# A gated cross-attention and quantized feed-forward block: the heads of blocks 2 to 7 sixteen ticks later, the feed-forward at a lag behind its second block

## The chip, the cores and the metric

The kernel runs on one Trainium2 chip, on 8 cores. Every core runs the same program on its own two of the 16 batch entries and shares nothing with the others but the weights it reads. The metric is the device time of the slowest core in microseconds.

A core has TensorE (PE, matmuls), VectorE (DVE), ScalarE (ACT), GpSimd (POOL) and SyncE (SP, which here issues all transfers). Each works through its own list in order and meets the others at semaphores.

## The reference

Input x and context are (16, 512, 512), in float32. With `ln` a layer norm without weights:

```
x = x + tanh(g_xattn) * attention(ln(x), ctx, ctx)
x = x + tanh(g_ffn)   * ffn(ln(x))

attention: 16 heads of 32; w = softmax(q k^T / sqrt(32), only where |i - j| <= 128); w v
ffn:       h = relu(x w1^T + b1), 512 -> 2048; h and w2 rounded to a float of 4+3 bits
           out = h w2^T + b2, rounded to 5+10 bits
```

## The kernel before

**Tiles.** A core's 1024 rows are eight blocks of 128 rows (`BLOCKS`), four to a batch entry (`BLK`). A query row sees only keys within 128, so a block needs its own key block and its neighbours: two key blocks for the first and last of an entry (blocks 0, 3, 4, 7), three for the others (1, 2, 5, 6). `window` tells which.

**Precision.** Queries and keys are split into two float16 halves (`q_split`, `k_split`), transposed on TensorE in `m_bank`, copied by VectorE to `packed_q` or `packed_k` and spread by SyncE's copies into `queries` and `keys` (L357, L367); blocks 0 and 1 go partly by direct copies. The first feed-forward product is done in three passes of float32 halves (`w1_hi`, `w1_lo`, `xt_hi`, `xt_lo`, L768), the second in 8-bit floats (`hq`, `w2_q`, L783).

**A head.** TensorE makes the scores (L817) into one of two `s_bank`s; VectorE masks them and takes the row maximum (L614); four heads' maxima are transposed (L734) and written into spare rows of `queries`. Nine ticks after its scores, a head's transposed scores are made (L798), with the maximum already in them; ScalarE takes the exponential (L467) and GpSimd clears the corners outside the window (L431), for a unit of four heads at a time; TensorE multiplies with the values (L854) into `o_bank`. Row sums come in one of two ways: for the first `PE_SUMS` units by more products with a block of ones into `f_bank`, a ScalarE copy (L475) and a transposed pick (L827); for the others ScalarE takes a second exponential, of the masked scores, and its sum (L481).

**The end of a block.** `OUT_COPY_AT` ticks on, VectorE copies `o_bank`; it is transposed, divided and gated into `x1` (L636, L642), normed (L574 to L583, with a power on GpSimd, L421), transposed again at `XT_AT` (L745) and split (L505, L655).

**The feed-forward** runs for two blocks at once (`HALF`), as a pass of 32 steps: 24 with eight matmuls of 256 columns each for the first product, then 8 with four matmuls of 512 columns for the second. There are four passes. VectorE adds the bias (L592) and the residual (L650).

**Weights.** w1 comes in 16 pieces, staged four deep in `hq` and `y16`; ScalarE copies the high half (L487), GpSimd subtracts for the low one (L440). w2 comes in 16 pieces staged two deep in `y` (L384) and is cast to 8 bits on VectorE (L684).

**What sets the order.** All engines' lists are written by one loop over `CLOCK`, ticks from -30 on. Head h of block n has its scores at tick 16n + h, and everything else has a lag to that: `KT_AT`, `QT_AT`, `STATS1_AT` and so on are ahead of it, `ST_LAG` 9, `PV_LAG` 15, `OUT_AT` 32, `XT_AT` 37 behind. The feed-forward starts at `FFN_AT`, tick 57, a step a tick: passes at ticks 57, 89, 121 and 153, the last at 185. The heads end at tick 127. A tick has no length of its own: it orders each list, and the waits do the rest. The jobs that share `m_bank` stand in a sorted list, `jobs`, and each waits for the last one's reader. SyncE's list is ordered by the same ticks, among them the loads of x and context for blocks 4 to 7 at ticks 16 to 19 (`BULK_AT`, L371).

Of the kernel before, what the change touches and what calls it, by code (L numbers as in the profile page):

```python
# [42 lines left out]
PE_SUMS = 10  # L43
# [27 lines left out]
FFN_AT = HEADS * (HALF - 1) + XT_AT + 4  # L71
# [4 lines left out]
W2_AT, W2_STEP = FFN_AT - 8, 2  # L76
BULK_AT = 16
# [7 lines left out]

def key_due(t, at, blocks):

    return [n for n in range(blocks) if t == at + (2 if n == 1 else HEADS * n)]


def query_due(t, at, blocks):

    return [n for n in range(blocks) if t == at + HEADS * n + (7 if n == 1 else 0)]


def head(t, lag, blocks):

    s = t - lag
    return [(s // HEADS, s % HEADS, s)] if 0 <= s < HEADS * blocks else []
# [7 lines left out]
def flamingo_block(nc, x, ctx_in, g_xattn, g_ffn, w1t, b1t, w2t, b2, picks, out):  # L107
# [12 lines left out]
    def due(t, at):  # L120

        return [n for n in range(BLOCKS) if t == HEADS * n + at]

    def ffn1_done_at(s, f):

        return FFN_AT + FFN_SLOTS * s + (3 * DC * (f + 1) - 1) // FFN1_RATE

    def ffn2_done_at(n):

        return FFN_AT + FFN_SLOTS * (n // HALF) + FFN1_SLOTS + FFN2_SLOTS * (n % HALF + 1) - 1  # L130
# [8 lines left out]
    def sums_due(t, at):  # L139

        return [n for n in range(BLOCKS) if pe_groups(n) and t == HEADS * n + GRP * (pe_groups(n) - 1) + at]
# [5 lines left out]
    CLOCK = range(K_HI_AT, FFN_AT + FFN_SLOTS * HALVES + 4)  # L147

    with ExitStack() as stack:
# [157 lines left out]
        def w2_stage(k):  # L307
            return y[:, k % 2, :]
# [3 lines left out]
        for n in range(BLOCKS):  # L312
            jobs.append((HEADS * n + OUT_AT, 1, "out", n))
            jobs.append((HEADS * n + XT_AT, 1, "xT", n))
# [3 lines left out]
        jobs += [(GRP * u + NMAXT_LAG, 3, "nmaxT", u) for u in range(BLOCKS * GROUPS)]  # L318
# [75 lines left out]
        def _(pool):  # L394
# [17 lines left out]
            for t in CLOCK:  # L412
# [22 lines left out]
                for f in range(FT):  # L435
                    for part in range(2):
                        if t == W1_AT + W1_STEP * f + 1 + part:
# [4 lines left out]
                                                    ).then_inc(w1_lo_done, 1)  # L442

# [82 lines left out]
        def _(dve):  # L526
            for t in CLOCK:
# [153 lines left out]
                for k in range(W2_PIECES):  # L681
                    if t == W2_AT + W2_STEP * k:
                        dve.wait_ge(w2_landed[k % 2], 16 * (k // 2 + 1))
                        nc.vector.tensor_copy(w2_q[:, k, :], w2_stage(k), saturate=False).then_inc(w2_done, 1)  # L684

# [6 lines left out]
        def _(pe):  # L692
# [55 lines left out]
            def ffn(t, part):  # L748

                s, n = divmod(t - FFN_AT, FFN_SLOTS)  # L750
                if not 0 <= s < HALVES:
                    return
# [35 lines left out]
            for t in CLOCK:  # L788
# [30 lines left out]
                ffn(t, 0)  # L819
                m_bank_jobs(t, 1)  # L820
                ffn(t, 1)
# [74 lines left out]
```

## Time and profile before

| | us |
|---|---|
| runs before (3), median | 266.32 |
| lowest to highest | 265.16 to 269.22 |
| span of the profiled execution, slowest core (7) | 264.2 |
| spans of the eight cores in it | 255.7 to 264.2 |
| TensorE, VectorE, ScalarE, GpSimd busy | 238.8, 160.6, 156.2, 75.5 |

The profiled execution has no time of its own beside its span; the span runs from the first to the last instruction on the slowest core, and the runs' times include what lies around it. The median of the runs is 2.1 us above that span. Busy times are shares of one engine; engines work beside each other, so they do not add up to the span. PE rows are matmuls, PEld the weight loads that overlap them.

### The profile page before, as it was taken

The page shows a single profiled execution, that of the slowest core. Times are in us where ns is not written, and L with a number is a line of the kernel's source. Part 1 is how long each engine was busy: PE and PEld are TensorE (multiplying, and loading weights), DVE is VectorE, ACT ScalarE, POOL GpSimd, SP SyncE. Part 2 cuts the span into 40 slices and gives each one's busy share as a digit, 9 for nine tenths or more (in the row PEclk, how much of TensorE's full clock was granted, in tenths as well). Part 3 has the DMA queues.
Part 4 walks back from the last instruction along what each step waited for, and adds up shares of the span by engine and source line. Part 5 has one row for each costly group of instructions (what it writes and reads, how often), then busy time and mean ns, then how long its engine had stood idle before and what let it go on. Part 6 is the DMA issues. An engine that isn't in the chain of part 4 may idle for free.

```text
span 264.2 us, 6563 instructions; the slowest of 8 cores (255.7 to 264.2 us)
## 1 busy us (share of the span) xinstructions
PE 238.8 (90%) x2500; PEld 184.1 (70%) x2500; DVE 160.6 (61%) x496; ACT 156.2 (59%) x426; POOL 75.5 (29%) x118
## 2 busy tenths in 40 slices
PE   6509888798888999999999999999999999999993
PEld 5508645554545888888568888875588888599961
DVE  2627989689799568777998665468656204500013
ACT  2602777567996777885787788786676432033310
POOL 6104667547557433110321121104101100000000
PEclk9776999889997799999999999999999999999999
DMA  6982679802753543254013200000110000110002
GB/s 143 257 190 70 154 196 347 205 2 79 165 160 79 141 137 85 83 141 100 0 47 104 54 4 0 2 0 4 40 42 1 2 2 0 40 42 0 2 0 79
DMA packets 12239, 21.14 MB, mean 80 GB/s; under 512 B 2256, under 2 KB 2256, under 8 KB 12208
## 3 DMA queue, kind: packets, MB, share of 16 engines
q1 hardware_dynamic: 12208, 20.73, 28.8%
q8 instruction: 20, 0.33, 0.5%
q14 instruction: 11, 0.09, 0.1%
HBM read 13.38 MB, written 2.10 MB: 59 GB/s over the span
## 4 chain that ended last, share of the span: by engine, by line
PE 74%; DVE 12%; DMA 5%; ACT 4%; issue 3%; SPq 0%; POOL 0%; DVEq 0%; ACTq 0%
PE f_bank L768 35%; PE f_bank L783 10%; PE t_bank L798 7%; PE o_bank L854 7%; PE s_bank L817 5%; DVE masked L614 4%; DMA keys<-keys 3%; PE m_bank L745 3%; DMA ctx_sb<-in_ctx 2%; PE m_bank L716 2%; PE m_bank L734 2%; ACT probs_t L467 1%; DVE q_split L688 1%; PE f_bank L827 1%; PE f_bank L803 1%
## 5 line engine op out<-in xcount | busy, mean ns | idle before, releaser
L614 DVE CUSTOM_DVE_ANT_0 masked<-s_bank,mask 128x256 f32<-128x256 f32 (+1 forms) x128 | 61.4, 486 | 17.9 <-PE s_bank L817 16.6
L467 ACT ACTIVATE probs_t<-t_bank 128x256 f32<-128x256 f32 (+1 forms) x128 | 54.1, 434 | 11.9 <-PE o_bank L854 6.0
L456 ACT ACTIVATE hq<-f_bank,b_sb 128x256 fp8e4<-128x256 f32 x64 | 30.3, 474 | 47.8 <-PE f_bank L768 47.7
L431 POOL TENSOR_SCALAR_AFFINE_SELECT probs_t<-probs_t 128x512 f32<-128x512 f32 x48 | 30.8, 657 | 95.8 <-ACT probs_t L467 95.8
L481 ACT ACTIVATE masked<-masked,nbias 128x256 f32<-128x256 f32 (+1 forms) x88 | 49.1, 558 | 0.2 <-DVE nbias L614 0.2
L817 PE MATMUL s_bank<-keys,queries 96*128 96x256 f16 (+1 forms) x128 | 39.6, 311 | 10.1 <-DMA keys<-keys 6.6
L768 PE MATMUL f_bank<-xt_hi,w_hi 128*128 128x256 f32 x256 | 44.1, 295 | 0.0
L768 PE MATMUL f_bank<-xt_lo,w_hi 128*128 128x256 f32 x256 | 43.8, 294 | 0.0
L768 PE MATMUL f_bank<-xt_hi,w_lo 128*128 128x256 f32 x256 | 43.5, 292 | 0.0
L798 PE MATMUL t_bank<-queries,keys 128*128 128x128 f16 x320 | 40.5, 226 | 2.6 <-ACT probs_t L467 2.1
L798 PEld LDWEIGHTS t_bank<-queries,keys 128*128 128x128 f16 x320 | 19.5, 98 | 24.6 <-issue 14.7
L768 PEld LDWEIGHTS f_bank<-xt_hi,w_hi 128*128 128x128 f32 x256 | 35.9, 193 | 0.1
L768 PEld LDWEIGHTS f_bank<-xt_lo,w_hi 128*128 128x128 f32 x256 | 35.8, 193 | 0.2 <-issue 0.2
L854 PE MATMUL o_bank<-probs_t,ctx_sb 128*32 128x128 f32 x640 | 35.8, 292 | 0.0
L768 PEld LDWEIGHTS f_bank<-xt_hi,w_lo 128*128 128x128 f32 x256 | 35.4, 191 | 0.4 <-issue 0.4
L783 PE MATMUL f_bank<-w_q,hq 128*128 128x512 fp8e4 x128 | 31.1, 379 | 0.0
L597 DVE COPY queries<-m_bank 32x512 f16<-32x512 f16 x22 | 9.5, 430 | 24.7 <-PE m_bank L734 24.6
L592 DVE TENSOR_TENSOR y<-f_bank,b_q 128x512 f16<-128x512 f32 x8 | 5.5, 686 | 28.1 <-PE f_bank L783 28.0
L817 PEld LDWEIGHTS s_bank<-keys,queries 96*128 96x128 f16 x128 | 12.8, 100 | 12.2 <-issue 8.4
L440 POOL TENSOR_TENSOR w_lo<-hq,w_hi 128x256 fp32r<-128x256 f32 x24 | 18.8, 796 | 6.6 <-ACT w_hi L487 6.6
L783 PEld LDWEIGHTS f_bank<-w_q,hq 128*128 128x128 fp8e4 x128 | 12.3, 97 | 11.0
L854 PEld LDWEIGHTS o_bank<-probs_t,ctx_sb 128*32 128x32 f32 x640 | 13.4, 110 | 9.0 <-issue 4.4
(78 smaller groups left out, 288.0 us busy)
## 6 DMA issues: line engine op xcount, KB each, us to landing
y<-in_L_ffn_w SPq DMA_DIRECT2D x20, 256.0 KB, 2.8
hq<-in_L_ffn_w SPq DMA_DIRECT2D x12, 256.0 KB, 5.0
ctx_sb<-in_ctx SPq DMA_DIRECT2D x8, 256.0 KB, 6.5
x<-in_x SPq DMA_DIRECT2D x8, 256.0 KB, 6.4
out_y<-y SPq DMA_DIRECT2D x8, 256.0 KB, 2.0
queries<-packed_q SPq DMA_DIRECT2D x14, 128.0 KB, 2.3
keys<-packed_k SPq DMA_DIRECT2D x12, 128.0 KB, 2.3
queries<-packed_q SPq DMA_DIRECT2D x14, 64.0 KB, 2.4
```

Source lines behind the costliest of these rows:

```text
L431: nc.gpsimd.affine_select(out=corner, in_=corner, compare_op=ALU.is_ge, fill=0.0, base=0, pattern=[[0, GRP], [-1 if before else 1, P]], ch ...
L440: nc.gpsimd.tensor_tensor(w1_lo[w1_tile(f)][:, rows], w1_stage(f)[:, rows], w1_hi[w1_tile(f)][:, rows].bitcast(F32), ALU.subtract).then_in ...
L456: nc.scalar.activation(hq[:, f, s % 2, :], f_bank[(f + 1) % 2][:, 0:HALF * P], ACT.Relu, bias=b1_sb[:, f:f + 1], saturate=False).then_inc( ...
L467: nc.scalar.activation(probs_t[:, u % PROBS, h % GRP, 0:width * P], t_bank[m % 2][:, 0:width * P], ACT.Exp, scale=SCALE).then_inc(expt_don ...
L481: nc.scalar.activation(scaled, scaled, ACT.Exp, bias=nbias[:, m:m + 1], scale=-1.0, accum_out=sums[:, n, h:h + 1]).then_inc(exp_done, 1)
L597: nc.vector.tensor_copy(group_of(queries[ROWS:P, n % QUERIES], g), nmax_broadcast()).then_inc(nmax_rows, 1)
L614: nc.vector.tensor_tensor_reduce(masked[:, m % 3, 0:width * P], s_bank[m % 2][:, 0:width * P], mask[:, col:col + width * P], -SCALE, BIG, ...
L768: last = nc.tensor.matmul(f_bank[(f + 1) % 2][:, 0:HALF * P], w[:, i % DC, f * P:(f + 1) * P], xt[:, i % DC, s % 2].rearrange("p t c -> p ...
L783: last = nc.tensor.matmul(f_bank[(tb + 1) % 2][:], hq[:, f, s % 2, tb * P:(tb + 1) * P], w2_q[:, f, :], start=(f == 0), stop=(f == FT - 1))
L798: last = nc.tensor.matmul(t_bank[m % 2][:, j * P:(j + 1) * P], keys[:, lo + j, place(h), :], queries[:, n % QUERIES, place(h), :], start=T ...
L817: nc.tensor.matmul(s_bank[m % 2][:, 0:width * P], queries[0:ROWS, n % QUERIES, place(h), :], keys[0:ROWS, lo:lo + width, place(h), :], sta ...
L854: last = nc.tensor.matmul(dst[h4 * DH:(h4 + 1) * DH, g * P:(g + 1) * P], values, probs_t[:, u % PROBS, h4, j * P:(j + 1) * P], start=(step ...
```

## The change

Every lag is now taken from `first_clock(n)`: 16n for blocks 0 and 1, and 16n + 16 (`LEAD`) for blocks 2 to 7. Ticks 32 to 47 have no scores. The key preparation of block 2 stays where it was (block 1 needs it), that of blocks 3 to 7 moves with their heads.

The feed-forward is tied to its blocks: pass s starts 41 ticks (`FFN_LAG`) after the first clock of its second block, and its 32 steps are spread evenly to the start of the next pass. With these numbers the passes start at ticks 57, 105, 137 and 169 and end at 201. The first has 48 ticks for its 32 steps, so that of three ticks two have a step; the others have a step a tick.

`PE_SUMS` goes from 10 to 8: units 8 and 9, the first half of block 2, get their row sums from ScalarE's second exponential.

The casts of w2 go from VectorE to GpSimd, and from ticks 49 to 79 to ticks 57 to 87. The loads of x and context for blocks 4 to 7 go from ticks 16 to 19 to ticks 26 to 29.

```diff
--- before.py
+++ after.py
@@ -40,7 +40,7 @@
 QUERIES = 3
 K_DIRECT, Q_DIRECT = 2, 1
 PROBS = 2
-PE_SUMS = 10
+PE_SUMS = 8
 W1_STAGES = 4
 W2_PIECES = 16
 
@@ -68,13 +68,14 @@
 KT_AT = -24
 K_HI_AT, K_LO_AT = KT_AT - 6, KT_AT - 5
 
-FFN_AT = HEADS * (HALF - 1) + XT_AT + 4
+LEAD = 16
+FFN_LAG = XT_AT + 4
 FFN1_RATE, FFN2_RATE = 8, 4
 
 WARM_UP = {K_HI_AT: 7, QT_AT + 1: 3} | {t: 2 for t in range(11)}
 W1_AT, W1_STEP = 1, 4
-W2_AT, W2_STEP = FFN_AT - 8, 2
-BULK_AT = 16
+W2_LAG, W2_STEP = FFN_LAG, 2
+BULK_AT = 26
 
 
 def window(qb):
@@ -83,20 +84,25 @@
     return lo, hi - lo + 1, (lo - qb + 1) * P
 
 
+def first_clock(n):
+
+    return HEADS * n + (LEAD if n >= HALF else 0)
+
+
 def key_due(t, at, blocks):
 
-    return [n for n in range(blocks) if t == at + (2 if n == 1 else HEADS * n)]
+    return [n for n in range(blocks) if t == at + (2 if n == 1 else HEADS * n if n < HALF + 1 else first_clock(n))]
 
 
 def query_due(t, at, blocks):
 
-    return [n for n in range(blocks) if t == at + HEADS * n + (7 if n == 1 else 0)]
+    return [n for n in range(blocks) if t == at + first_clock(n) + (7 if n == 1 else 0)]
 
 
 def head(t, lag, blocks):
 
-    s = t - lag
-    return [(s // HEADS, s % HEADS, s)] if 0 <= s < HEADS * blocks else []
+    return [(n, t - lag - first_clock(n), HEADS * n + t - lag - first_clock(n)) for n in range(blocks)
+            if 0 <= t - lag - first_clock(n) < HEADS]
 
 
 def unit(t, lag, blocks):
@@ -119,15 +125,25 @@
 
     def due(t, at):
 
-        return [n for n in range(BLOCKS) if t == HEADS * n + at]
+        return [n for n in range(BLOCKS) if t == first_clock(n) + at]
+
+    def ffn_at(s, step):
+
+        base = first_clock(HALF * s + HALF - 1) + FFN_LAG
+        after = first_clock(HALF * s + 2 * HALF - 1) + FFN_LAG
+        return base + step * (after - base) // FFN_SLOTS
+
+    def ffn_step(t):
+
+        return [(s, step) for s in range(HALVES) for step in range(FFN_SLOTS) if t == ffn_at(s, step)]
 
     def ffn1_done_at(s, f):
 
-        return FFN_AT + FFN_SLOTS * s + (3 * DC * (f + 1) - 1) // FFN1_RATE
+        return ffn_at(s, (3 * DC * (f + 1) - 1) // FFN1_RATE)
 
     def ffn2_done_at(n):
 
-        return FFN_AT + FFN_SLOTS * (n // HALF) + FFN1_SLOTS + FFN2_SLOTS * (n % HALF + 1) - 1
+        return ffn_at(n // HALF, FFN1_SLOTS + FFN2_SLOTS * (n % HALF + 1) - 1)
 
     def sums_on_pe(u):
         return u < PE_SUMS
@@ -138,13 +154,14 @@
 
     def sums_due(t, at):
 
-        return [n for n in range(BLOCKS) if pe_groups(n) and t == HEADS * n + GRP * (pe_groups(n) - 1) + at]
+        return [n for n in range(BLOCKS) if pe_groups(n) and t == first_clock(n) + GRP * (pe_groups(n) - 1) + at]
 
     def rsums(n):
 
         return sum(1 + (0 < pe_groups(i) < GROUPS) for i in range(n + 1))
 
-    CLOCK = range(K_HI_AT, FFN_AT + FFN_SLOTS * HALVES + 4)
+    W2_AT = first_clock(HALF - 1) + W2_LAG
+    CLOCK = range(K_HI_AT, ffn_at(HALVES - 1, FFN_SLOTS) + 4)
 
     with ExitStack() as stack:
         def sb(name, shape, dt):
@@ -310,12 +327,12 @@
 
         jobs = []
         for n in range(BLOCKS):
-            jobs.append((HEADS * n + OUT_AT, 1, "out", n))
-            jobs.append((HEADS * n + XT_AT, 1, "xT", n))
+            jobs.append((first_clock(n) + OUT_AT, 1, "out", n))
+            jobs.append((first_clock(n) + XT_AT, 1, "xT", n))
         for t in CLOCK:
             jobs += [(t, 3, "kT", n) for n in key_due(t, KT_AT, BLOCKS)]
             jobs += [(t, 2, "qT", n) for n in query_due(t, QT_AT, BLOCKS)]
-        jobs += [(GRP * u + NMAXT_LAG, 3, "nmaxT", u) for u in range(BLOCKS * GROUPS)]
+        jobs += [(first_clock(u // GROUPS) + GRP * (u % GROUPS) + NMAXT_LAG, 3, "nmaxT", u) for u in range(BLOCKS * GROUPS)]
         jobs.sort()
 
         def split_bank(kind, n):
@@ -440,6 +457,11 @@
                             nc.gpsimd.tensor_tensor(w1_lo[w1_tile(f)][:, rows], w1_stage(f)[:, rows],
                                                     w1_hi[w1_tile(f)][:, rows].bitcast(F32), ALU.subtract
                                                     ).then_inc(w1_lo_done, 1)
+
+                for k in range(W2_PIECES):
+                    if t == W2_AT + W2_STEP * k:
+                        pool.wait_ge(w2_landed[k % 2], 16 * (k // 2 + 1))
+                        nc.gpsimd.tensor_copy(w2_q[:, k, :], w2_stage(k), saturate=False).then_inc(w2_done, 1)
 
         @block.scalar
         def _(act):
@@ -678,11 +700,6 @@
                                                        scalar=1 / SCALE, in1=nmax[:, u % 2, 0:GRP], op0=ALU.mult,
                                                        op1=ALU.subtract).then_inc(nmax_done, 1)
 
-                for k in range(W2_PIECES):
-                    if t == W2_AT + W2_STEP * k:
-                        dve.wait_ge(w2_landed[k % 2], 16 * (k // 2 + 1))
-                        nc.vector.tensor_copy(w2_q[:, k, :], w2_stage(k), saturate=False).then_inc(w2_done, 1)
-
                 for n in query_due(t, Q_LO_AT, BLOCKS):
                     dve.wait_ge(q_hi_done, n + 1)
                     nc.vector.tensor_tensor(q_split[:, n % 2, :, 1, :], by_head(norm1[:]),
@@ -745,11 +762,8 @@
                             last = nc.tensor.transpose(m_bank[:, c * P:(c + 1) * P], src[:, c * P:(c + 1) * P], ident[:])
                         last.then_inc(outT_done if kind == "out" else xT_done, 1)
 
-            def ffn(t, part):
-
-                s, n = divmod(t - FFN_AT, FFN_SLOTS)
-                if not 0 <= s < HALVES:
-                    return
+            def ffn(s, n, part):
+
                 if n < FFN1_SLOTS:
                     for k in range(part * FFN1_RATE // 2, (part + 1) * FFN1_RATE // 2):
                         f, i = divmod(n * FFN1_RATE + k, 3 * DC)
@@ -816,9 +830,11 @@
                         pe.wait_ge(max_done, m - 1)
                     nc.tensor.matmul(s_bank[m % 2][:, 0:width * P], queries[0:ROWS, n % QUERIES, place(h), :],
                                      keys[0:ROWS, lo:lo + width, place(h), :], start=True, stop=True).then_inc(scores_done, 1)
-                ffn(t, 0)
+                for s, step in ffn_step(t):
+                    ffn(s, step, 0)
                 m_bank_jobs(t, 1)
-                ffn(t, 1)
+                for s, step in ffn_step(t):
+                    ffn(s, step, 1)
                 m_bank_jobs(t, 2)
 
                 for n in sums_due(t, PV_LAG + 4):
```

## Rows read from the trace of the kernel before

**Rows 1.** The page's head, TensorE's busy time, the chain by engine.

```profile
span 264.2 us, 6563 instructions; the slowest of 8 cores (255.7 to 264.2 us)
...
PE 238.8 (90%) x2500; PEld 184.1 (70%) x2500; DVE 160.6 (61%) x496; ACT 156.2 (59%) x426; POOL 75.5 (29%) x118
...
PE 74%; DVE 12%; DMA 5%; ACT 4%; issue 3%; SPq 0%; POOL 0%; DVEq 0%; ACTq 0%
```

**Rows 2.** Stages: length; busy us of PE, PEld, DVE, ACT, POOL; clock, DMA share, GB/s.

```profile
20.70:34.70 14.00, 12.48 (x119) 10.03 (x122) 12.79 (x46) 6.95 (x17) 8.53 (x11) 0.88 0.45 118
34.70:48.90 14.20, 12.86 (x200) 7.96 (x204) 13.59 (x44) 10.88 (x26) 10.51 (x15) 1.00 0.94 274
48.90:73.40 24.50, 20.61 (x317) 12.69 (x308) 18.98 (x58) 17.98 (x44) 13.43 (x19) 0.93 0.41 102
73.40:86.40 13.00, 10.59 (x151) 6.88 (x150) 12.74 (x44) 10.53 (x33) 7.98 (x11) 0.83 0.37 111
86.40:137.40 51.00, 51.00 (x526) 39.87 (x524) 39.33 (x137) 37.82 (x122) 13.49 (x20) 0.98 0.35 94
137.40:189.90 52.50, 52.50 (x562) 40.60 (x561) 35.15 (x114) 40.25 (x116) 11.84 (x19) 1.00 0.10 27
189.90:230.20 40.30, 40.30 (x377) 32.31 (x376) 15.98 (x43) 17.19 (x50) 3.76 (x7) 1.00 0.03 9
230.20:260.20 30.00, 29.95 (x225) 25.88 (x223) 2.90 (x5) 7.60 (x16) 0.00 (x0) 1.00 0.07 26
```

**Rows 3.** VectorE's timeline: masks of heads 30, 31 and 32 (start, us).

```profile
47.91 0.55 DVE L614 CUSTOM_DVE_ANT_0 masked<-s_bank,mask 128x384 f32<-128x384 f32 x1
...
48.38 0.55 DVE L614 CUSTOM_DVE_ANT_0 masked<-s_bank,mask 128x384 f32<-128x384 f32 x1
...
51.34 0.56 DVE L614 CUSTOM_DVE_ANT_0 masked<-s_bank,mask 128x384 f32<-128x384 f32 x1 [2.19 <-PE s_bank L817]
```

**Rows 4.** The chain in time, last pass (start us, us, what).

```profile
230.20 23.03 PE f_bank L768 x192
253.23 6.94 PE f_bank L783 x32
```

**Rows 5.** Core 1, the first feed-forward pass, columns as rows 2.

```profile
79.00:128.90 49.90, 49.90 (x525) 38.99 (x524) 40.28 (x141) 38.27 (x123) 13.86 (x20) 1.00 0.35 97
```

**Rows 6.** TensorE's timeline, head 32's score; landing of the key copies (line 357).

```profile
50.98 0.32 PE L817 MATMUL s_bank<-keys,queries 96*128 96x384 f16 x1 [1.36 <-issue]
...
DMA to landing us min/median/max: 2.0/2.3/6.0
```

**Rows 7.** Groups of instructions: count, busy us, mean ns, idle before and releaser.

```profile
L467 ACT ACTIVATE probs_t<-t_bank 128x256 f32<-128x256 f32 (+1 forms) x128 | 54.1, 434 | 11.9 <-PE o_bank L854 6.0 <-PE f_bank L854 4.2 <-PE t_bank L798 1.2
L481 ACT ACTIVATE masked<-masked,nbias 128x256 f32<-128x256 f32 (+1 forms) x88 | 49.1, 558 | 0.2 <-DVE nbias L614 0.2
...
L431 POOL TENSOR_SCALAR_AFFINE_SELECT probs_t<-probs_t 128x512 f32<-128x512 f32 x48 | 30.8, 657 | 95.8 <-ACT probs_t L467 95.8
...
L481 ACT ACTIVATION_READ_ACCUMULATOR masked<-masked,nbias 128x1 f32 x88 | 17.6, 200 | 0.0
...
L688 DVE TENSOR_TENSOR q_split<-norm,q_split 128x512 f16<-128x512 f32 x8 | 7.6, 952 | 1.7 <-ACT q_split L499 1.7
...
L684 DVE CAST w_q<-y 128x512 fp8e4<-128x512 f32 x16 | 6.9, 432 | 0.0
...
L660 DVE BATCH_NORM_STATS2 stats<-x 128x6 f32<-128x512 f32 x8 | 5.5, 685 | 4.5 <-DMA x<-in_x 4.5
```

**Rows 8.** Timelines of VectorE and GpSimd around 78.5 us.

```profile
78.63 1.38 DVE L583 TENSOR_SCALAR norm<-x,aggr,rstd 128x512 f32<-128x512 f32 x1
...
78.35 1.38 POOL L416 TENSOR_TENSOR k_split<-ctx_sb,k_split 128x512 f16<-128x512 f32 x1
```

**Rows 9.** Transfers to landing of the page; SyncE's waits (total us, times, longest).

```profile
y<-in_L_ffn_w SPq DMA_DIRECT2D x20, 256.0 KB, 2.8
...
SPq L384 <- DVE w_q L684: 29.7, 11, 4.4
```

## The prediction

> **What bounds the kernel now.** I read the page's head and chain first. TensorE is busy for 238.8 of 264.2 us and makes 74% of the chain that ended last; VectorE makes 12% [rows 1]. An average over the span hides two regimes, so the next view is busy time by stage on the slowest core [rows 2]. The program has one clock of ticks, which orders each engine's list but does not itself take time. Head 0 is masked at 20.7 us, head 31 at 48.4 us, head 32 at 51.3 us [rows 3]; the feed-forward opens at 86.4 us (tick 57). From there to 230.2 us every stretch has TensorE at 100%, while VectorE has 39.3 of 51.0 us and 35.2 of 52.5 us, ScalarE 37.8 and 40.3 [rows 2]. Ahead of 86.4 us it is the other way: VectorE has 12.8 of 14.0, 13.6 of 14.2, 19.0 of 24.5 and 12.7 of 13.0 us. So before tick 57 VectorE (and its latencies) sets the pace, at 65.7 us for 57 ticks, and after it TensorE does. An attention head costs VectorE time before tick 57 and TensorE time behind it: moving a block across that line is the whole question.
>
> Three prices come from the TensorE side. The last feed-forward pass runs alone: 23.03 + 6.94 = 30.0 us [rows 4]. The second pass takes 52.5 us with 32 heads beside it, mostly of three key blocks: (52.5 - 30.0) / 32 = 0.70 us of TensorE a head, with the block's transposes in it. The first takes 51.0 us on this core and 49.9 us on core 1, whose clock was never lowered [rows 2, 5]: 0.62 us a head, since two of its blocks have two key blocks only.
>
> One stall stands out: head 32 comes 2.2 us late to VectorE [rows 3], and on TensorE its score had 1.36 us of idle with no engine to blame [rows 6]. It needs the keys of block 3, whose copies landed up to 6.0 us after issue against a median of 2.3 [rows 6]. The DMA share of 34.7 to 48.9 us is 0.94: the x and context loads issued at tick 16 are in the way.
>
> **The change part by part.** All sums are against this execution's span of 264.2 us on core 7; the median of the runs shown is 266.3 us, 2.1 above it, and I carry the difference over.
>
> *Ticks 0 to 31 (28.1 us now).* Heads of blocks 0 and 1 stay. Block 2's query preparation leaves ticks 4 to 13 and takes the place of block 3's at 20 to 29, so one preparation is gone from this stretch: four VectorE operations of 512 columns, by the rows of two of them 3 x 0.69 + 0.95 = 3.0 us, and block 3's key copy, about 0.7 us [rows 7]. VectorE is busy over 90% here, so most of 3.7 us shows; the first microseconds wait for TensorE, so I take 3.0. Head 31 is masked about 45.9 us.
>
> *The drain, ticks 32 to 47 (22 to 24.5 us now, with 16 heads).* No scores are issued. What is left is a chain for block 1: transposed scores and exponentials of heads 23 to 31, on ScalarE 9 x 0.42 (54.1 / 128), with about three weight casts, two splits and one row copy of about 0.6 us between them: 7.5 us; two selects of 0.66; then the last products, the sum's copy and its transposed picks, some 2.5 us [rows 7]. That is 11 us, of which one or so overlaps head 31: I take 10. Below it cannot go under ScalarE's 7.5, above not over the 24.5 us that the stretch takes with its 16 heads. The key copies of block 3 are issued in the drain, at tick 42, after the bulk loads of ticks 26 to 29 have had some 8 us, so the 2.2 us stall goes. Those loads are needed from tick 50, and SyncE issues block 2's query copies behind them at tick 30, wanted at 48: covered by the drain. Head 32 is then issued at about 56.
>
> *Ticks 48 to 56.* Nine masks at 0.47 us (start to start [rows 3]) make 4.3 us. Between them stand seven 512-column operations for block 1's output and norm and block 4's queries at about 0.69 us [rows 7] = 4.8 us, and small ones for some 1.6 us: 10.7 us. ScalarE gets block 2's row exponentials (0.56 + 0.20 us each), but no transposed scores before tick 57. The feed-forward opens at 56.0 + 10.8 = 66.8 us instead of 86.4: **-19.6 us**.
>
> *The first pass, ticks 57 to 104.* It has 48 ticks for its 32 steps, and the heads beside it grow by 16, block 2's, with three key blocks: 16 x 0.70 = 11.2 us on top of 49.9: 61.1 us of TensorE. The other engines: VectorE 48 ticks at 35.15 / 32 = 1.10 us, 53 us less the output arithmetic, about 51 (84%); ScalarE about the same. Now they are at 77%. Heads come at 1.27 us each instead of 1.6, in a pattern of two ticks with feed-forward and one without, and around a block's start VectorE needs over 1.3 us a tick. Two-deep score banks smooth one tick. I price these stalls at 2.0 us; the bounds are 0 (the second pass runs at its pure cost on both cores, though at 67%) and 8 us (a tick of 1.44 us, a little under the 1.5 us of ticks 48 to 56 now).
>
> *The clock.* From tick 41 to 57 TensorE has little but nine scores and two sets of transposes: 3 of 13 us. In this trace, granted clock fell to 0.83 in the stretch to 86.4 us after 10.6 of 13.0 us busy, and to 0.93 around the stall. The pass opened at half clock there and lost 51.0 - 49.9 = 1.1 us. I take 2.0 us (bounds 1.1, as now, and 3.4, as if three times as much of the pass ran so).
>
> *Row sums.* Units 8 and 9 lose 24 products and four picks on TensorE, in ticks 47 to 55 before, where it was not the bound; eight exponentials on ScalarE, 8 x (0.56 + 0.20) = 6.1 us by the rows and less as they overlap, fall into ticks 50 to 58, where its transposed exponentials are missing. Zero; without that cover at most those 6.1 us.
>
> *w2 casts.* VectorE loses 16 x 0.43 = 6.9 us, 4.5 of the casts from ahead of tick 57 (not counted again) and the rest from under TensorE. GpSimd gains 16 operations that no row prices: between a select of 512 columns, 0.66 us, and a two-input subtraction of 512 columns, 1.38 us [rows 7, 8]. With one input as the select has I take 0.8: 13 us over 38 us of ticks 57 to 87, where selects, splits and rstd need some 20. Zero on the path, but two things hang on it, below.
>
> From tick 105 on, TensorE's work is that of tick 89 before. Sum: -19.6 + (61.1 + 2.0 + 2.0 - 51.0 = 14.1) = -5.5 us, span 258.7, **time 260.8 us**.
>
> A price of its own for the shared memory port: the norm of a block took 1.38 us where a statistics pass over as many columns takes 0.69, and it stood beside a GpSimd subtraction that had started 0.28 us before it and lasted to within 0.3 us of its end [rows 7, 8]. The Trainium skill (SBUF — State Buffer, "SBUF: two separate sides") says that GpSimd and a VectorE operation in a two-port mode or with two SBUF inputs lock each other out for a whole instruction. This trace agrees for that pair. It speaks against casts on GpSimd; by it the first pass is dearer, which is the third rival.
>
> **The rivals.** *Same: the first pass is no longer TensorE's.* VectorE, ScalarE and the chains over GpSimd pace 48 shorter ticks. For it: at 84% with lumps, ahead of 86.4 us TensorE was 15% idle at 1.2 us a tick. Against: two of its three blocks have two key blocks. Stalls of 7 us instead of 2: 265.8 us.
>
> *Same or just faster: port blocking.* In ticks 57 to 87 some 15 VectorE operations (maxima, norms, splits) can meet a cast; at half a cast each, 0.4 us, plus the casts that wait in turn, 3 us reach TensorE through the masks: 263.8 us.
>
> *Slower: GpSimd waits for w2 with the selects behind it.* w2 has two stages. A cast frees a stage, SyncE issues (0.4), the transfer lands in 2.8 us, then the next cast: 4 us for two pieces, against four ticks of 1.27 = 5.1. SyncE's list has key and query copies of 2.4 us a set in between, and it waited for w2 up to 4.4 us at a time [rows 9]. If each piece holds GpSimd 0.9 us over its slack, 16 x 0.9 = 14 us, less the 2.0 already in the sum, delay the selects and so the products: 273 us. It decides from a mean wait of (5.5 + 5.3 + 2.0) / 16 = 0.8 us a piece past the slack. Against: VectorE never once idled for a w2 piece, and the select has three ticks until it is wanted.
>
> **How the numbers follow.** Forecast 0.58 (256.5 to 262.5 us), first rival 0.20, port 0.12, slower rival 0.10, of which about half passes 2%. 2% is 5.3 us and about what a measurement can tell from no change; the forecast lies right at that edge, so 0.46 of its 0.58 and a little of the port's give faster 0.48; slower 0.06; within 0.46. The range takes in the forecast's bounds and the first two rivals: 256.5 to 267.0.
>
> **What would show it.** Feed-forward's first product at 65 to 70 us on a core like 7; the first score of block 2 without DMA idle; TensorE at 100% to the end of the first pass, 61 to 66 us long; the second pass 52.5 us as now. Wrong would be: TensorE idle in the first pass behind VectorE's minimum or GpSimd's selects; GpSimd idle for a w2 transfer; a drain of over 13 us; a granted clock under 0.8 after the pass has opened.

## The result: slower by 1.4%, and the profile after

Over nine runs each, the changed kernel takes 269.99 us (269.23 to 273.03) and the kernel before 267.45 us (265.16 to 270.96). The ratio is 1.0144, with a 95% interval of 1.011 to 1.0177: slower clear of noise, by less than 2%. The forecast was 260.8 us with a range to 267.0. (Comparisons leave out disturbed runs, so a ratio can differ a little from the quotient of two medians.)

The page of the kernel after, its head, busy times and chain:

```profile
span 268.0 us, 6481 instructions; the slowest of 8 cores (263.1 to 268.0 us)
...
PE 237.7 (89%) x2448; PEld 181.7 (68%) x2448; DVE 158.3 (59%) x483; ACT 160.3 (60%) x439; POOL 84.2 (31%) x134
...
PE 73%; DVE 10%; ACT 6%; DMA 5%; issue 4%; POOL 1%; SPq 0%; DVEq 0%; ACTq 0%
```

Against [rows 1] nothing is strange here: every engine does about the same work, and the span is 3.8 us longer. The stages tell more. These are those of the slowest core, 1, with the columns of [rows 2]; the cuts are head 0, the end of head 31's mask, head 32, the feed-forward's opening and the ends of its four passes.

```profile
21.10:48.30 27.20, 24.05 (x299) 16.72 (x301) 23.22 (x83) 16.98 (x40) 17.76 (x24) 0.95 0.47 127
48.30:64.60 16.30, 12.77 (x255) 8.90 (x247) 10.05 (x20) 10.47 (x21) 12.11 (x17) 1.00 0.68 200
64.60:76.20 11.60, 7.12 (x30) 3.48 (x30) 10.81 (x32) 6.58 (x18) 5.72 (x8) 0.50 0.34 100
76.20:141.00 64.80, 62.25 (x672) 45.88 (x670) 49.53 (x173) 53.40 (x170) 26.92 (x42) 0.98 0.37 99
141.00:193.90 52.90, 52.90 (x564) 40.89 (x563) 36.71 (x119) 41.10 (x118) 12.13 (x19) 1.00 0.10 27
193.90:234.00 40.10, 40.10 (x376) 32.14 (x375) 15.82 (x42) 17.19 (x50) 3.64 (x6) 1.00 0.03 9
234.00:264.00 30.00, 29.99 (x225) 25.92 (x223) 2.89 (x4) 7.60 (x16) 0.00 (x0) 1.00 0.07 26
```

The feed-forward does open earlier, and its last three passes are nearly those of before. The second line is new: 16.3 us in which no head is scored and no engine is full, TensorE at 12.8, GpSimd at 12.1. In the fourth line the first pass takes 64.8 us.

Head 0 starts anywhere from 16 to 21 us into the span, by core and run, in both kernels. So I read the stages of all eight cores from VectorE's masks (the start of each head's mask), TensorE's first feed-forward product and, for the end of a pass, the start of VectorE's bias addition for its second block, and take the median. All runs of this study stand in one table, in us; "opens" counts from head 0. Behind the opening the cores of a run differ by little over a microsecond in a stage; ahead of it they differ by up to 3.5 us, the waits for head 32's keys among them (1.6 to 4.4 us from head 31 to 32 in the kernel before, 16.4 to 18.3 in the kernel after). The medians separate what the slowest core's total blurs.

| kernel | head 0 to 31 | head 31 to 32 | head 32 to opening | opens | first pass | ratio to before |
|---|---|---|---|---|---|---|
| before | 27.7 | 3.3 | 34.1 | 65.7 | 50.1 | 1 |
| after | 27.2 | 16.6 | 11.1 | 55.4 | 64.7 | 1.014 |
| e1_lead8 | 26.3 | 11.7 | 23.4 | 61.4 | 58.5 | 1.022 |
| e13_lead8b | 26.6 | 11.7 | 23.7 | 61.9 | 58.5 | 1.023 |
| e3_w1late | 27.2 | 17.1 | 11.1 | 55.3 | 65.0 | 1.019 |
| e4_k3early | 27.6 | 15.5 | 11.0 | 54.4 | 64.8 | 1.011 |
| e8_drain | 27.2 | 16.1 | 11.0 | 54.6 | 64.8 | 1.015 |
| e12_k3w1 | 27.5 | 14.5 | 11.0 | 53.0 | 64.6 | 1.011 |
| e9_fewsums | 27.1 | 16.7 | 11.1 | 54.9 | 65.3 | one run, sums incomplete |
| e10_warm | 27.0 | 17.9 | 10.7 | 56.0 | 64.4 | 1.017 |
| e5_lead0b | 27.8 | 1.4 | 33.6 | 62.8 | 50.0 | 0.986 |
| e6_bulk26 | 28.0 | 1.4 | 34.0 | 63.4 | 50.5 | 0.987 |
| e11_lead0b_dve | 27.8 | 1.4 | 33.7 | 63.1 | 49.9 | 0.989 |
| e7_delay | 26.9 | 16.4 | 14.9 | 58.5 | 65.6 | 1.038 |

So on the median core the opening comes 10.3 us earlier (forecast 19.6 on core 7) and the first pass is 14.6 us longer (forecast 14.1, of 51.0 on that core). The second pass went from 52.0 to 52.6 us. That is the loss. The opening's 10.3 us are not the delay's alone: the later loads by themselves give 2.3 of them (e6_bulk26 in the table), all parts but the delay 2.9 (e5_lead0b).

### The profile page after: what moved, and what is told of

The parts are those of the page before. It is cut to its first block, busy times and chain, and to the rows that moved or that the text cites. A ratio compares the mean times of both kernels' runs of the same rounds, so it can differ in the third digit from the quotient of the medians.

```text
span 268.0 us, 6481 instructions; the slowest of 8 cores (263.1 to 268.0 us)
## 1 busy us (share of the span) xinstructions
PE 237.7 (89%) x2448; PEld 181.7 (68%) x2448; DVE 158.3 (59%) x483; ACT 160.3 (60%) x439; POOL 84.2 (31%) x134
## 4 chain that ended last, share of the span: by engine, by line
PE 73%; DVE 10%; ACT 6%; DMA 5%; issue 4%; POOL 1%; SPq 0%; DVEq 0%; ACTq 0%
PE f_bank L782 33%; PE f_bank L797 9%; PE t_bank L812 8%; PE o_bank L870 7%; PE s_bank L831 6%; DMA keys<-keys 3%; PE m_bank L762 3%; DVE masked L636 2%; PE m_bank L733 2%; ACT probs_t L489 2%; DMA ctx_sb<-in_ctx 2%; PE m_bank L751 2%; PE f_bank L817 1%; DVE q_split L705 1%; DVE x L664 1%
## 5 line engine op out<-in xcount | busy, mean ns | idle before, releaser
L636 DVE CUSTOM_DVE_ANT_0 masked<-s_bank,mask 128x256 f32<-128x256 f32 (+1 forms) x128 | 61.6, 487 | 19.7 <-PE s_bank L831 17.9
L503 ACT ACTIVATE masked<-masked,nbias 128x384 f32<-128x384 f32 (+1 forms) x96 | 54.0, 562 | 6.5 <-DVE nbias L636 6.4
L870 PE MATMUL o_bank<-probs_t,ctx_sb 128*32 128x128 f32 x640 | 34.5, 283 | 0.0
L831 PEld LDWEIGHTS s_bank<-keys,queries 96*128 96x128 f16 x128 | 12.8, 100 | 18.4 <-DVE nbias L636 9.0
L619 DVE COPY queries<-m_bank 32x512 f16<-32x512 f16 x24 | 10.3, 430 | 24.3 <-PE m_bank L751 24.1
L457 POOL TENSOR_TENSOR w_lo<-hq,w_hi 128x256 fp32r<-128x256 f32 x24 | 18.3, 779 | 12.0 <-ACT w_hi L509 12.0
L797 PEld LDWEIGHTS f_bank<-w_q,hq 128*128 128x128 fp8e4 x128 | 12.3, 98 | 10.9
L503 ACT ACTIVATION_READ_ACCUMULATOR masked<-masked,nbias 128x1 f32 x96 | 19.1, 199 | 0.0
```

What stands on the lines that cost most here:

```text
L457: nc.gpsimd.tensor_tensor(w1_lo[w1_tile(f)][:, rows], w1_stage(f)[:, rows], w1_hi[w1_tile(f)][:, rows].bitcast(F32), ALU.subtract).then_in ...
L503: nc.scalar.activation(scaled, scaled, ACT.Exp, bias=nbias[:, m:m + 1], scale=-1.0, accum_out=sums[:, n, h:h + 1]).then_inc(exp_done, 1)
L619: nc.vector.tensor_copy(group_of(queries[ROWS:P, n % QUERIES], g), nmax_broadcast()).then_inc(nmax_rows, 1)
L636: nc.vector.tensor_tensor_reduce(masked[:, m % 3, 0:width * P], s_bank[m % 2][:, 0:width * P], mask[:, col:col + width * P], -SCALE, BIG, ...
L797: last = nc.tensor.matmul(f_bank[(tb + 1) % 2][:], hq[:, f, s % 2, tb * P:(tb + 1) * P], w2_q[:, f, :], start=(f == 0), stop=(f == FT - 1))
L831: nc.tensor.matmul(s_bank[m % 2][:, 0:width * P], queries[0:ROWS, n % QUERIES, place(h), :], keys[0:ROWS, lo:lo + width, place(h), :], sta ...
```

## The drain, read line by line

Core 1 of the kernel after, from head 31's mask to head 32's score; four timelines (VectorE, ScalarE and GpSimd, SyncE, TensorE), columns as [rows 3]:

```profile
47.78 0.56 DVE L636 CUSTOM_DVE_ANT_0 masked<-s_bank,mask 128x384 f32<-128x384 f32 x1
...
58.07 0.47 ACT L489 ACTIVATE probs_t<-t_bank 128x384 f32<-128x384 f32 x1
...
61.78 0.60 ACT L497 ACTIVATE hq<-f_bank 128x512 f32<-128x512 f32 x1 [2.20 <-PE f_bank L870]
...
58.10 0.69 DVE L561 COPY packed_k<-m_bank 128x1024 f16<-128x1024 f16 x1 [0.60 <-PE m_bank L733]
...
57.97 1.42 POOL L457 TENSOR_TENSOR w_lo<-hq,w_hi 128x256 fp32r<-128x256 f32 x2
59.34 1.09 POOL L448 TENSOR_SCALAR_AFFINE_SELECT probs_t<-probs_t 128x512 f32<-128x512 f32 x1
...
59.79 0.49 SPq L374 DMA_DIRECT2D keys<-packed_k  x1
...
62.43 0.27 PE L843 MATMUL f_bank<-ident,hq 128*128 128x4 f32 x1 [0.72 <-ACT hq L497]
...
64.25 0.32 PE L831 MATMUL s_bank<-keys,queries 96*128 96x384 f16 x1 [0.76 <-issue]
```

Head 31's exponential ends at 58.5 us, 10.8 after its mask; I had priced that part at 7.5, ScalarE's work alone, and ScalarE idled for 2.6 us in it, waiting for TensorE and VectorE. The last selects then stand behind two halves of a w1 piece (57.97, with 1.42 us) and begin at 59.34, the last products end at 61.7, sum copy and picks at 63.5: 4.9 us from the exponential's end, priced at 3.8. Head 32's mask begins 1.1 us after that, priced at nothing. With the microsecond I took off for overlap, and 0.3 lost in rounding, this makes the 6.8 us by which the drain was missed on this core (6.6 on the median core).

What head 32 waits for at the end, 0.76 us with no engine to blame, is the landing of block 3's key copies. VectorE had packed these keys only at 58.8 us, the copies went out from 59.79 on, four of them at 0.6 us each, and the last landed at 64.2. It is so on all eight cores: the picks end 15.7 us after head 31's mask on each, the last key copy lands 15.9 to 17.8 us after it, and the score follows within 0.1 us. Core 6 has the longest such wait:

```profile
63.07 0.34 PE L831 MATMUL s_bank<-keys,queries 96*128 96x384 f16 x1 [2.18 <-issue]
```

## The experiments

Theory D: the delay costs more than it returns, because the drain is long and cannot be filled. In its first form it also said that the drain would not shorten with fewer heads in it. Rivals: the other parts of the change (casts on GpSimd) cost the time; or the cost goes with the amount of attention moved.

**How much delay.** The one edit of e1_lead8:

```diff
-LEAD = 16
+LEAD = 8
```

> LEAD 8 instead of 16. Theory D (the drain is a latency chain of about 16.6 us from head 31 to head 32 that does not shorten with fewer heads in it; each head kept inside it is free): the feed-forward opens about where it does now (54 to 57 us after head 0), the first pass has 8 heads fewer beside it, -5.6 us: ratio to the kernel before about 0.995. Rival C (it is the amount of attention moved that costs; each moved head costs the same): halfway, ratio 1.007. Rival G (w2 casts on GpSimd cost it): unchanged, 1.014.

Measured: 1.0218 (1.014 to 1.0295). None of the three named this. Theory D's 0.995, with a drain that does not shorten, failed as the others did; G's 1.014 lies at the edge of the interval, and e5_lead0b below rules G out. The drain shrank to 11.7 us, but head 32 to the opening took 23.4 us, and the opening came only 4.3 us before that of the kernel before. One flaw of the run was that the last w2 cast and the product waiting for it stood on the same tick; e13_lead8b moves the casts:

```diff
-LEAD = 16
+LEAD = 8
-W2_LAG, W2_STEP = FFN_LAG, 2
+W2_LAG, W2_STEP = FFN_LAG - 8, 2
```

> LEAD 8 with the casts of w2 at ticks 49 to 79, since in run e1_lead8 the last cast and the product that waits for it fell on the same tick, 87. If that tie lengthened the first pass: 56 to 57.5 us instead of 58.5, ratio near halfway between 0.986 (LEAD 0) and 1.014 (LEAD 16), 0.998 to 1.004. If 8 ticks of delay cost as much as 16: 1.010 or more.

Measured: 1.023 (1.017 to 1.0289), first pass 58.5 us as without it, so that tie cost nothing. Eight ticks of delay are at least as bad as sixteen. The waits of TensorE in e13_lead8b (core 2, timeline from 60 us) show a kind that sixteen ticks did not have so thickly. From head 31 to the opening, waits for `m_bank` of over 0.2 us add up to 4.7 us on the median core, against 1.2 both in the kernel after and in e5_lead0b:

```profile
62.47 1.12 PE L762 MATMUL m_bank<-ident,out_t 128*128 128x128 f32 x4 [0.25 <-DVE queries L619]
64.77 1.03 PE L733 MATMUL m_bank<-ident,k_split 128*128 128x128 f16 x8 [1.18 <-DVE attn L658]
...
70.50 1.03 PE L733 MATMUL m_bank<-ident,q_split 128*128 128x128 f16 x8 [0.56 <-DVE queries L619]
73.27 1.11 PE L762 MATMUL m_bank<-ident,norm 128*128 128x128 f32 x4 [1.09 <-DVE packed_q L576]
```

Jobs on `m_bank` wait for the reader of the last: a block's key transposition for another block's output, a norm's for another's query copy. A delay of half a block puts the lags of the old block and the leads of the new one side by side. That this is why 8 is no better than 16 is my reading of these waits; no run takes it away.

**The parts without the delay.** `LEAD = 0` as the only edit (e2_lead0) gives no time: the first product with w2 would come at tick 81, the last cast of w2 at tick 87, behind selects that need products of later ticks, and the program would wait for itself. So e5_lead0b takes the casts to their old ticks as well:

```diff
-LEAD = 16
+LEAD = 0
-W2_LAG, W2_STEP = FFN_LAG, 2
+W2_LAG, W2_STEP = FFN_LAG - 8, 2
```

> The other three parts without the delay: LEAD 0, w2 casts on GpSimd at their old ticks 49 to 79, 8 units of PE sums, bulk loads at tick 26. If the delay carries the loss (heads moved under TensorE cost 14.6 us there and return 10.3): no drain, head 32 within 2 us of head 31, feed-forward open 61 to 63 us after head 0, first pass 50 us; ratio 0.985 to 0.995. If the other parts cost time (GpSimd's casts ahead of selects): 1.005 or more.

Measured: 0.9856 (0.9803 to 0.9909), 262.2 us. The delay turns a gain of 1.4% into a loss of 1.4% (the casts are eight ticks later with it, which cost nothing at `LEAD = 8`). It opens 62.8 us after head 0 and the first pass takes 50.0: the delay buys 7.4 us at the opening and pays 14.7 in the pass.

e6_bulk26 is the kernel before with one number changed:

```diff
-BULK_AT = 16
+BULK_AT = 26
```

> The kernel before with only the loads of x and context for blocks 4 to 7 at tick 26 instead of 16. If those loads hold back the key copies of block 3: head 32 follows head 31 after 1.7 us on every core instead of 1.7 to 6, feed-forward 1.5 to 3 us earlier on the median core, ratio 0.990 to 0.995. If the copies are late anyway: 1.000.

Measured: 0.9866 (0.9795 to 0.9937). Nearly the whole gain of e5_lead0b is this line, and the two intervals cannot tell the runs apart. The slowest landing of a key copy on core 7 fell from the 6.0 us of [rows 6] to 3.4, and head 32 follows head 31 after 1.4 us on every core (median 3.3 in the kernel before). There the last of block 3's key copies landed 1.2 to 3.8 us after head 31's mask; here it lands 1.4 us ahead of it. Core 7:

```profile
DMA to landing us min/median/max: 2.0/2.3/3.4
```

e11_lead0b_dve is e5_lead0b with the casts of w2 back on VectorE (L684 of the kernel before), their loop taken from GpSimd's list.

```diff
-                        pool.wait_ge(w2_landed[k % 2], 16 * (k // 2 + 1))
-                        nc.gpsimd.tensor_copy(w2_q[:, k, :], w2_stage(k), saturate=False).then_inc(w2_done, 1)
+                        dve.wait_ge(w2_landed[k % 2], 16 * (k // 2 + 1))
+                        nc.vector.tensor_copy(w2_q[:, k, :], w2_stage(k), saturate=False).then_inc(w2_done, 1)
```

> The kernel of run e5_lead0b (no delay, bulk loads at 26, 8 units of PE sums) with the casts of w2 back on VectorE, ticks 49 to 79. If the casts on GpSimd bring something by themselves: feed-forward opens 0.7 to 2 us later than in e5_lead0b (five casts of 0.43 us ahead of it on the engine that sets the pace), ratio 0.988 to 0.992. If moving them is worth nothing: 0.985 as e5_lead0b.

Measured: 0.9888 (0.9826 to 0.995), opening 0.3 us later. The ratio is that of the first forecast, the opening is not (0.7 to 2 us later), and the interval holds e5_lead0b's 0.9856 too. By the stages, the casts on GpSimd are worth no more than 0.3 us without a delay. They harm nothing either: no port blocking shows in the first pass, 50.0 against 49.9 us. This run also differs from e6_bulk26 by the row sums alone (`PE_SUMS` 8 against 10): the opening comes 0.3 us earlier and the pass is 0.6 us shorter, so units 8 and 9 on ScalarE cost nothing without the delay. With it they were not taken back.

**The delay with the casts on VectorE and the loads at tick 16.** e7_delay has both undone (the w2 loop as in e11_lead0b_dve, at ticks 49 to 79, and `BULK_AT = 16`) and keeps LEAD 16.

> The delay with the other parts undone as far as it can be: LEAD 16, w2 casts on VectorE at ticks 49 to 79, bulk loads at tick 16; 8 units of PE sums stay, since block 2's would meet the feed-forward in the same bank. If the delay carries the loss: drain 16 to 17 us, first pass 64 to 66 us, ratio 1.012 to 1.020. If GpSimd's casts made the first pass long: pass 61 to 62 us, ratio 1.002 to 1.006.

Measured: 1.0384 (1.0308 to 1.046): worse than the change itself. The drain is 16.4 us, so nothing in it came from the other parts. Head 32 to the opening is 14.9 us instead of 11.1. VectorE's timeline (core 4):

```profile
61.08 0.75 DVE L659 SCALAR_TENSOR_TENSOR x<-attn,tg,x 128x512 f32<-128x512 f32 x1
64.95 0.43 DVE L701 CAST w_q<-y 128x512 fp8e4<-128x512 f32 x1 [3.12 <-DMA y<-in_L_ffn_w]
```

The first cast waits 3.12 us for its piece, with the masks behind it in the list; seven of the eight cores have such waits, 2.0 to 3.5 us in all. So with this delay the move to GpSimd, and to later ticks, does seem to guard something: a late piece there holds nobody that is urgent. On core 1 of the kernel after, GpSimd waited 2.0 us for a piece once, ahead of the opening, and no wait of TensorE on GpSimd shows in its first pass. The run undoes two things at once; the waits speak for the casts, and no run separates them from the loads.

**What fills the drain.** e3_w1late moves half of w1:

```diff
-W1_AT, W1_STEP = 1, 4
+W1_LATE = 8
+def w1_at(f):
+    return 1 + 4 * f if f < W1_LATE else 48 + 2 * (f - W1_LATE)
```

The loads, copies and subtractions of w1 then go by `w1_at(f)` (these lines are left out here).

> The changed kernel with the copies and subtractions of w1 pieces 8 to 15 at ticks 48 to 62 instead of 33 to 61: GpSimd, 6.0 of 6 us busy in the drain, and ScalarE lose about 5 us of work there. If GpSimd's queue paces the drain (selects behind w1's low halves), head 31 to head 32 falls from 16.7 to about 12 us and the ratio to 1.000; if the in-order chain over TensorE, VectorE and ScalarE does, the drain stays over 15 us and the ratio at 1.012.

Measured: 1.0185 (1.0125 to 1.0246), drain 17.1 us. With the keys where they are, GpSimd's queue does not pace it. Nor did the w1 load that stood ahead of the key copies in SyncE's list: here none does, the copies went out 0.5 us sooner, and they landed no sooner (16.2 to 17.7 us after head 31's mask). e4_k3early:

```diff
-    ... HEADS * n if n < HALF + 1 else first_clock(n))]
+    ... HEADS * n if n < HALF + 2 else first_clock(n))]
```

> The changed kernel with the keys of block 3 prepared at their old ticks (18 to 26) and not in the drain. If head 32 waits for their copies and for the 1.3 us of GpSimd and 0.6 us of ScalarE they take in the drain, the drain falls by 1.5 to 2.5 us, with 1 us more in ticks 16 to 31: ratio about 1.010. If not, 1.014 to 1.018.

Measured: 1.0113 (1.008 to 1.0147), drain 15.5, 0.4 us more ahead of it, opening 1.0 us earlier. The drain fell by 1.1 us where 1.5 to 2.5 were forecast; the ratio is as said. e8_drain has both edits and moves block 0's norm and its transposition 7 ticks on (its entry in `jobs` as well, left out here):

```diff
+XT0_LATER = 7
-        return [n for n in range(BLOCKS) if t == first_clock(n) + at]
+        return [n for n in range(BLOCKS) if t == first_clock(n) + at + (XT0_LATER if n == 0 and at in (NORM2_AT, XT_AT) else 0)]
```

> The changed kernel with three things out of the drain's way together: keys of block 3 at their old ticks, w1 pieces 8 to 15 at ticks 48 to 62, and block 0's norm and its transposition 7 ticks later. Each of the first two alone moved the drain by -1.1 and +0.5 us. If they hid one another (late copies behind late selects), and the order of TensorE's list at tick 37 held up the last heads: drain 12 to 13 us instead of 16.6, ratio 1.000 to 1.004. If ScalarE's exponentials and copies alone fill it: drain over 14.5, ratio 1.009 or more.

Measured: 1.015 (1.0092 to 1.0208), drain 16.1: over 14.5, as the second theory had it, but not for its reason. The postponed transposition was itself put badly, ahead of block 3's query transposition, which waited 1.42 us for its reader, and the last products stood behind that. e12_k3w1 drops that third edit:

> The changed kernel with block 3's keys at their old ticks and w1 pieces 8 to 15 at ticks 48 to 62, and block 0's norm where it was. Alone they gave drains of 15.5 and 17.1 us (16.6 without either). If late key copies and late selects hid one another: drain 13.5 to 14.5 us, ratio 1.003 to 1.009. If the chain is held elsewhere too (ScalarE's exponentials waiting for products, the sums' copy and picks): 15 us or more, ratio 1.010 or more.

Measured: 1.0114 (1.0064 to 1.0164), drain 14.5 us. Two edits that gave -1.1 and +0.5 alone give -2.1 together, since each had hidden the other. The feed-forward opens 1.4 us earlier than in e4_k3early, yet the ratio is the same and above the 1.003 to 1.009 forecast: the slowest core's time does not show that difference. The drain's end on core 4 of e12_k3w1 (GpSimd's last selects, and the stage from head 31's mask to head 32's):

```profile
56.77 1.36 POOL L452 TENSOR_SCALAR_AFFINE_SELECT probs_t<-probs_t 128x512 f32<-128x512 f32 x2 [0.77 <-ACT probs_t L493]
...
47.10:61.20 14.10, 12.27 (x249) 8.77 (x246) 8.15 (x20) 7.77 (x16) 5.85 (x9) 1.00 0.74 201
```

The selects now follow the exponential. TensorE is busy for 12.3 of 14.1 us, with one gap over 0.4 us (0.7, for the sums' copy): products with values and with ones, transposed scores, block transposes and picks. Its own list is close to the length of the drain, and that I had not counted at all.

e9_fewsums takes some of that work away. It leaves out two of three key blocks in the row sums of block 1, whose output is then not the reference's (the first line is shown; the second ends the shorter sums):

```diff
-                    for dst in (o_bank, f_bank[n % 2]) if sums_on_pe(u) else (o_bank,):
+                    for dst in (o_bank, f_bank[n % 2]) if sums_on_pe(u) and (step == 0 or u < GROUPS) else (o_bank,):
```

> The changed kernel with block 1's products with the block of ones made for the first key block only (two of three steps left out, so block 1's row sums are not the reference's): 8 steps of four products, 0.22 us each, 1.8 us of TensorE less, nearly all in the drain. Theory P (the drain is TensorE's own list, 13.4 of 16.6 us busy, with both kinds of product 0.66 us a step): drain 14.5 to 15.3 us. Rival L (latency through selects, exponentials and the sums' copy and picks, which stay): 16.2 us or more.

Measured once: drain 16.7 us on the median core, no change; the rival holds. The picks end 15.5 to 16.0 us after head 31's mask (15.7 in the kernel after), and head 32 follows the landing of the key copies here too. With the late keys and selects in place, TensorE's list is not what decides. Whether it decides once they are gone, as in e12_k3w1, was not tried; 12.3 of 14.1 us says that little could be left.

**The clock.** e10_warm:

```diff
+                if first_clock(HALF) <= t < first_clock(HALF) + ST_LAG:
+                    if t == first_clock(HALF):
+                        pe.wait_ge(expt_done, HEADS * HALF)
+                    for _ in range(3):
+                        nc.tensor.matmul(t_bank[0][:, 0:P], ident[:], ident[:], start=True, stop=True)
```

> The changed kernel with three more 128x128 products of the identity in each of ticks 48 to 56, into a bank that is read by nobody then. If half clock at the opening is what the first pass costs over its 61.1 us: granted clock 1.00 through ticks 48 to 60, first pass 61.5 to 63 us instead of 64.7, ratio 1.006 to 1.010; ticks 48 to 56 stay at 11 us since VectorE sets them. If the pass loses its time to waits: 64 us or more and 1.013.

Measured: 1.0165 (1.0082 to 1.0247). Core 4, the stretch from head 32 to the opening, and the first pass:

```profile
63.50:74.20 10.70, 9.11 (x78) 7.81 (x76) 10.42 (x30) 6.49 (x17) 5.74 (x8) 1.00 0.46 117
74.20:138.60 64.40, 61.02 (x668) 44.61 (x665) 49.54 (x174) 53.26 (x169) 28.00 (x42) 1.00 0.37 100
```

The granted clock is 1.00 where the kernel after had 0.50 on core 1, and head 32 to the opening is 0.4 us shorter, yet the pass takes 64.4 us instead of 64.7. The half clock had reached 1.2 to 3.9 us into the pass in the kernel after, by core, and the pass was 64.0 to 65.3 us long there, longest where it reached furthest; here it is 64.2 to 64.6. TensorE now idles for 3.4 of 64.4 us, where it idled for 2.5 of 64.8 on core 1 of the kernel after: at full clock part of the gain is waited away. Waits on TensorE there (who waits, for whom, total us, times, longest):

```profile
PE t_bank L812 <- ACT probs_t L489: 2.1, 5, 0.7
PE s_bank L837 <- DVE nbias L636: 0.8, 2, 0.7
```

## Why the prediction was wrong, by its own steps

- *The sign.* The change is slower by 1.1 to 1.8%; faster by 2% was forecast. The side is that of the slower rival, its mechanism (GpSimd held by w2) is not what happened.
- *The drain, the step that failed.* Taken at 10 us, measured 16.6 on the median core, within the wide bounds (7.5 to 24.5). The opening was missed by 9.3 us (-10.3 for -19.6), and, with rounding, the drain makes 6.6 of them, ticks 0 to 31 make 2.5 and ticks 48 to 56 0.3. I priced one engine's chain, ScalarE's, and took one microsecond off for overlap. Left out were ScalarE's waits in it, the selects behind w1 halves, and the key copies of block 3. I wrote that the bulk loads were past them by tick 42, and they were, but on core 1 VectorE had packed these keys only at 58.8 us and they landed at 64.2, the last thing that head 32 waited for. TensorE's own list, 12 to 13 us of work, was not counted either; e9_fewsums shows that it did not decide here. Moving the keys and the w1 pieces away took 2.1 us off the drain (e12_k3w1); what holds the remaining 14.5 us was not taken apart by a run. The text named a drain over 13 us as what would make it wrong.
- *Ticks 0 to 31.* 3.0 us were to go; 27.7 became 27.2 us. VectorE did lose about 3 us of work there (12.8 + 13.6 = 26.4 us busy in [rows 2], 23.2 in the first line of the stages above), but waits took its place. A busy share of over 90% did not mean that VectorE alone set the pace.
- *The stall at head 32.* Its cause was right: as one number in the kernel before, the later loads are worth 1.3% by themselves (e6_bulk26). That it goes was wrong for the change itself. Without the delay the wait goes; with it, the same key copies are made in the drain and head 32 waits for them again, 0.3 to 2.2 us by core. It should have been priced apart from the delay; it is the change's only clear gain.
- *Ticks 48 to 56.* 10.8 us forecast, 11.1 measured.
- *The first pass.* 61.1 us of TensorE plus 2.0 for stalls and 2.0 for the clock were forecast; 64.7 us were measured on the median core. The 61.1 hold: at full clock, in e10_warm, TensorE is busy for 61.0 us, so a moved head costs (61.0 - 49.9) / 16 = 0.69 us, priced at 0.70. The split of the rest is partly luck. TensorE idled for 2.5 us; the half clock added 0.5 to 1.7 us of busy time over those 61.0, by core; and with it gone, e10_warm is only 0.3 us shorter on the median core, so the two terms do not simply add.
- *Row sums and w2 casts.* Nothing on the path, as said; e11_lead0b_dve shows both, for the kernel without the delay. A cast took 0.62 us on GpSimd, a little under the lower bound I gave (0.66):

```profile
L464 POOL CAST w_q<-y 128x512 fp8e4<-128x512 f32 x16 | 9.8, 624 | 2.0 <-DMA y<-in_L_ffn_w 2.0
```

- *The rivals.* TensorE giving up the first pass: it does idle in it, 2.5 of 64.8 us, but not 7. Port blocking: 3 us forecast for it, 0.1 found between e5_lead0b and e11_lead0b_dve, without the delay; with it, no run has the casts alone taken back. GpSimd held by w2: one wait of 2.0 us in the row above, and no wait of TensorE on GpSimd in the pass.
- *The sum, with measured terms, median core:* -10.3 + 14.6 + 0.6 = +4.9 us. The mean of the eight cores' spans moved by 5.1 in the profiles, which fits. The slowest core's span moved by 3.8 there and the medians of the runs by 2.5: the slowest of eight depends on their spread too, and the start of head 0 alone spreads over 5 us.

The chance of 0.06 for slower by over 2%, and the top of the range at 267.0, rested on bounds for the first pass. The drain's bounds of 7.5 to 24.5 us were stated and then not carried into the range; with them it would have held the result.

## What to carry to other kernels

A gap in a software pipeline must be priced from every engine's list in it, and from the order in which they release one another, not from the longest single chain; when the chain is latency, taking one link away shows another, and two edits may be worth what neither is alone. Moving a block from where the cheap engine waits to where the dear one is full costs its whole price there (16 x 0.70 us and stalls), and is repaid only if the place it leaves shrinks by as much: here it shrank by 10.3 of the 14.6 us, and by only 7.4 over the kernel that has all but the delay (e5_lead0b). And test each part of a bundled change alone: one number in SyncE's order carried nearly all the gain, and the version with it and without the delay, e5_lead0b, has the lowest median of this study at 262.2 us, 1.4% under the kernel before; e6_bulk26, at 262.6 us, cannot be told from it and changes one line.

## What the hardware showed that I had not expected

- A residual addition with two memory inputs took 1.19 us beside two GpSimd selects, the first of which had started before it and the second of which lasted to within 0.6 us of its end, and 0.75 us without one (VectorE and GpSimd, core 1 of the kernel after; the other seven cores show 1.19 at the same place):

```profile
50.48 1.19 DVE L664 SCALAR_TENSOR_TENSOR x<-attn,tg,x 128x512 f32<-128x512 f32 x1
66.80 0.75 DVE L664 SCALAR_TENSOR_TENSOR x<-attn,tg,x 128x512 f32<-128x512 f32 x1
...
49.90 1.22 POOL L448 TENSOR_SCALAR_AFFINE_SELECT probs_t<-probs_t 128x512 f32<-128x512 f32 x2 [1.85 <-ACT probs_t L489]
```

  By the Trainium skill (SBUF — State Buffer, "SBUF: two separate sides"), a VectorE operation with two SBUF inputs and a GpSimd operation that reads SBUF lock each other out; this trace agrees on a second pair of operations, with 0.44 us. Even so, 16 more GpSimd operations beside VectorE cost the first pass nothing measurable without the delay (50.0 against 49.9 us), where TensorE was busy throughout.
- TensorE at half its clock in the 11.6 us ahead of a pass (0.50 granted), and at full clock from 27 small extra products instead, gave pass times of 64.7 and 64.4 us and 0.4 us ahead of the pass. In this kernel the half clock fell where TensorE waited for other engines for much of the time, busy for 7.1 of 11.6 us on core 1, and cost little there.
